# Attention transposes in a 16-stage kernel: TensorE replaced by squares of 32 on VectorE and an exchange through DRAM

## Chip, cores and metric

One core of one Trainium2 chip runs the whole kernel in one launch. The metric is device time in microseconds (us) of that core. Engines: TensorE (PE; PEld is its weight load), VectorE (DVE), ScalarE (ACT), GpSimd (POOL), and SyncE (SP), which issues all transfers (DMA).

## The reference, cut to what matters

Four layers run over 8 sequences of 256 tokens with 128 features, each layer a mixer ("attn") and a feed-forward part ("ffn"): stages 0 to 7, all in fp32. Only stages 4 and 6 are changed. Both are softmax attention; stage 6 has a learned selection of keys as an additive bias, stage 4 a causal mask with 16 heads. What both compute, per head:

```python
scores = jnp.einsum('bqhd,bkhd->bhqk', qq, kk) * scale
scores = scores + bias            # causal mask, stage 6: also the selection
probs = jax.nn.softmax(scores, axis=-1)
y = jnp.einsum('bhqk,bkhd->bqhd', probs, v)
```

Scores come with queries on partitions and keys along the row. The product with the values contracts over keys, so the probabilities must stand with keys on partitions: they have to be transposed, and this transposition is what the change touches.

## The kernel before

The tokens are cut into four chunks of 512 (`NC = 4`, two sequences each). A stage for one chunk, (s, c), is a task; `TASKS` gives three lanes, each with its own part (`ROOM` columns) of one SBUF tile, `arena`: lane 0 does chunk 0, lane 1 chunk 1, lane 2 chunks 2 and 3 in turn. The eight PSUM banks are shared. Weights of the stages share two tiles `W[0]` and `W[1]`; SP loads the weights of a later stage over those of an earlier one when all chunks are through with the latter (`OVER`, `stage_over`).

`stage_steps` names the steps of a stage, `PARTS` their parts by engine with planned lengths (P TensorE, A ACT, V DVE, G POOL, D SP). The order in which each engine goes through all its parts is written out by hand in a table, `TURNS`: a place number for every part of every step; where a part may run on one of two engines, a negative number means the second. `order_of_steps` sorts the parts by it and hands out the PSUM banks. Each engine then runs its list in that order and waits on semaphores where data or room is missing, so a part that is late holds everything behind it on its engine.

Attention in stages 4 and 6 goes in 8 units per task. A unit is four heads' (or two heads' two halves') scores for 256 queries, and its exponentials stand in a buffer `pexp` of 1536 columns, of which a task has two. Its steps, with `s` the stage:

- `s.ex`, twice a unit: TensorE makes scores in two banks; DVE adds the mask or bias, writes the result from the bank to `pexp` and reduces the row extreme (lines 2190 and 2192, 128 and 256 columns); ACT takes the exponential in place in `pexp` with the row sum.
- `s.nm`, twice: DVE takes the reciprocal of the sums (line 2198), POOL multiplies (lines 2565, 2566).
- `s.tr`, three times: TensorE transposes four squares of 128 x 128 into a bank (helper line 1220; all other matmuls have line 1216), and DVE (line 2204) or ACT (helper line 1668) evicts the bank to `third`.
- `s.pv`: TensorE multiplies the values with the transposed probabilities. In stage 6, `6.qk` and `6.v` make queries, keys and values per unit, and `6.o` projects.

`ew` and `er` (lines 1172, 1181, 1186) write expert shares to DRAM and spread them over partitions in the routed stages 1, 5 and 7; POOL scales hidden blocks by them (line 2513), of which four (stage 7: five) have room at a time (`HIDDEN`).

The removed step on TensorE, and the wait of the product on its three evictions:

```python
def transposes(b, srcs):
    for j, s in enumerate(srcs):
        ins = e.transpose(bank[b.i][:, j * 128:j * 128 + s.shape[0]], s, cst("ident"))
    ins.then_inc(full[b.i], 1)
...
for k in range(3):
    on.wait_ge(*emptied(u("T", f"{s}.tr", c, n * 3 + k)))
```

Of the kernel before, what the change touches and what calls it, by code (L numbers as in the profile page):

```python
# [37 lines left out]


# [17 lines left out]
def places(entries):  # L57
    at, out = 0, {}
    for name, n in entries:
# [38 lines left out]
         "2.h": "q", "6.ex": "q", "6.pv": "d"}  # L98
HOP = {"P": 0.25, "A": 0.15, "V": 0.15, "G": 0.15, "D": 2.0}
# [33 lines left out]
THIRDS = {1: 5, 4: 5, 6: 4}  # L133
HELD = {("0.dt", 0): [("b", 0, ("0.dc", 0, 0), 1, 1)], ("0.bc", 0): [("c", 0, ("0.ac", 3, 0), 1, 1)], ("0.ac", 0): [("Y", 0, ("0.y", 0, 0), 4, 1)], ("1.pv", 0): [("Y", 0, ("1.y", 0, 0), 8, 1)],
# [11 lines left out]
for _u in range(UNITS):  # L146
# [18 lines left out]
}  # L165
KINDS = sorted({k for e in EMITS.values() for k in e} | {"zc", "km_a", "km_v", "dA", "hc_v", "hc_g"})
# [35 lines left out]
def stage_steps(s, c):  # L202
# [6 lines left out]
    def attention(keys, vals):  # L209


        for u in range(UNITS + 2):
            if u < UNITS:
                needs = keys(u)
                if s == 1:
                    add("1.sc", u, *needs, *[("1.tr", 3 * u - 6 + k) for k in range(3) if u >= 2])
                    needs = [("1.sc", u)]
                for h in range(2):
                    n = 2 * u + h
                    add(f"{s}.ex", n, *needs, *([(f"{s}.tr", 3 * u - 6 + h), (f"{s}.tr", 3 * u - 4)] if u >= 2 else []))  # L220
                    add(f"{s}.nm", n, (f"{s}.ex", n))
            if 1 <= u <= UNITS:
                for k in range(3):
                    g = (u - 1) * 3 + k
                    halves = [(f"{s}.nm", 2 * u - 2 + h) for h in ((0,), (1,), (0, 1))[k]]
                    add(f"{s}.tr", g, *halves, *([(f"{s}.pv", (g - THIRDS[s]) // 3)] if g >= THIRDS[s] else []))
            if u >= 2:
                add(f"{s}.pv", u - 2, *[(f"{s}.tr", (u - 2) * 3 + k) for k in range(3)], *vals(u - 2),
                    *([(f"{s}.pv", u - 3)] if u >= 3 else []))
# [89 lines left out]
    if s == 4:  # L319
        add("4.vz")  # L320
        add("4.v", 0, ("4.vz", 0), ("4.c", 0, PREP))
        for i in range(16):
            add("4.qk", i, ("load", 0, PREP, 4), *([("4.ex", last_reader(i - 5))] if i >= 5 else []))
# [9 lines left out]
    if s == 6:  # L333
# [14 lines left out]
        for u in range(UNITS):  # L348
            add("6.o", u, ("6.pv", u), *([("6.o", u - 1)] if u else []))
# [10 lines left out]
def weight_steps():  # L360

    loads = [("load", s, 0, [need for q in OVER[s] for c in range(NC) for need in ([("f", 0, c, q)] if q else [("0.in", 1, c, 0), ("0.dt", 0, c, 0)])]
              + [("4.st", n, PREP, 0) for n in range(4) if s == 4]) for s in OVER]
    loads += [("4.l", 0, n, [("4.st", n - 2)] if n >= 2 else []) for n in range(4)] + [("4.k", 0, 0, [("4.l", 0)])]
# [3 lines left out]
        ("1.a", 1, 0, [("0.dt", 0, 0, 0)]), ("3.b", 3, 0, [("1.n", 0, 0, 1)]), ("4.b", 4, 0, [("load", 0)]), ("4.c", 4, 0, [("load", 0)]), ("6.b2", 6, 0, [("load", 0)])]  # L368
# [2353 lines left out]
```

## Time and profile before

| | before |
|---|---|
| runs | 1311.95, 1315.55, 1318.73 us (median 1315.55) |
| span of the profiled execution | 1314.2 us; no other time of it is given |
| TensorE busy | 1262.0 us (96%) |
| DVE, ACT, POOL busy | 927.8, 901.5, 777.6 us |
| mean granted TensorE clock | 0.975 of full speed |
| DMA | 66.74 MB |

The span goes from the first to the last instruction. A matmul's shown duration includes a tail in which the next one already runs, so what a group costs is read from its start to the start of the next.

### The profile page before, as it was taken

How to read it: one execution, taken by the hardware profiler on the slowest of the kernel's cores; microseconds unless marked ns; L12 is line 12 of the kernel's file. 1: busy time of each engine (PE TensorE's matmuls, PEld its weight loads, DVE VectorE, ACT ScalarE, POOL GpSimd, SP SyncE). 2: the span in 40 equal slices, each digit the busy share in tenths (PEclk: the TensorE clock that was granted, in tenths of full speed). 3: DMA queues.
4: the chain of work that ended last, by engine and by line, in shares of the span. 5: the costliest groups of instructions: out<-in, count | busy, mean ns of one | idle time of the engine just before them, and what ended most of it. 6: DMA issues, size and time to landing. Idle time of an engine off the chain costs nothing.

```text
span 1314.2 us, 25939 instructions
## 1 busy us (share of the span) xinstructions
PE 1262.0 (96%) x8634; PEld 888.8 (68%) x8634; DVE 927.8 (71%) x3613; ACT 901.5 (69%) x2507; POOL 777.6 (59%) x853
## 2 busy tenths in 40 slices
PE   8799689999998999999999999999999999999997
PEld 4355356668744777777776777777788877776665
DVE  5979988867768788767656454787597678655254
ACT  6848899968574898766867666376778758765231
POOL 2989987668457867575655855356524524433434
PEclk9769989999998999999999999999999999999999
DMA  8753000110061000111000101101200011002430
GB/s 284 203 131 95 9 1 2 58 58 2 1 197 34 1 2 2 58 73 30 37 2 2 65 1 68 65 2 66 84 3 2 1 62 29 1 1 66 112 98 24
DMA packets 26373, 66.74 MB, mean 51 GB/s; under 512 B 2945, under 2 KB 7809, under 8 KB 25473
## 3 DMA queue, kind: packets, MB, share of 16 engines
q1 hardware_dynamic: 26240, 65.10, 16.4%
q8 instruction: 69, 1.13, 0.3%
q14 instruction: 64, 0.52, 0.1%
HBM read 61.74 MB, written 3.34 MB: 50 GB/s over the span
## 4 chain that ended last, share of the span: by engine, by line
PE 82%; DVE 9%; ACT 4%; POOL 2%; issue 2%; POOLq 0%; DVEq 0%; ACTq 0%
PE bank L1216 71%; PE bank L1220 11%; DVE arena L2126 2%; ACT arena L1668 2%; DVE arena L1935 2%; ACT L1668 1%; DVE stats L1949 1%; DVE arena L2192 1%; DVE stats L1938 1%; POOL arena L2566 1%; ACT bank L1668 1%; DVE arena L2190 1%; ACT X L1668 0%; POOL stats L2489 0%; DVE arena L2204 0%
## 5 line engine op out<-in xcount | busy, mean ns | idle before, releaser
L1668 ACT ACTIVATE arena<-arena 128x256 f32<-128x256 f32 (+4 forms) x804 | 355.6, 447 | 31.8 <-DVE arena L2192 15.0
L1668 ACT ACTIVATE arena<-bank 128x512 f32<-128x512 f32 (+3 forms) x354 | 190.9, 570 | 199.4 <-PE bank L1216 125.0
L1216 PE MATMUL bank<-XT,W 128*128 128x512 f32 (+1 forms) x720 | 287.5, 534 | 0.4 <-DVE arena L2204 0.3
L1216 PEld LDWEIGHTS bank<-W,arena 128*128 128x128 f32 x1888 | 230.2, 193 | 41.1 <-issue 35.7
L2513 POOL TENSOR_TENSOR arena<-arena 128x512 f32<-128x512 f32 (+2 forms) x108 | 171.3, 1600 | 137.5 <-DVE arena L1935 55.1
L1216 PE MATMUL bank<-W,arena 128*128 128x128 f32 (+1 forms) x1888 | 239.1, 277 | 1.1 <-POOL arena L2513 0.7
L1216 PE MATMUL bank<-arena 128*32 128x128 f32 (+8 forms) x2864 | 222.2, 335 | 6.9 <-DVE arena L2192 4.1
L2565 POOL TENSOR_TENSOR arena<-arena 128x256 f32<-128x256 f32 x192 | 118.6, 618 | 169.6 <-DVE arena L2198 169.1
L2566 POOL TENSOR_TENSOR arena<-arena 128x512 f32<-128x512 f32 x192 | 201.0, 1047 | 0.0
L1216 PEld LDWEIGHTS bank<-arena 128*32 128x32 f32 (+4 forms) x2864 | 147.0, 151 | 79.6 <-issue 52.8
L1220 PE MATMUL bank<-CF,arena 128*128 128x128 f32 x1312 | 181.7, 277 | 8.7 <-POOL arena L2566 5.3
L1216 PEld LDWEIGHTS bank<-XT,W 128*128 128x128 f32 x720 | 128.7, 192 | 84.5 <-issue 77.9
L1220 PEld LDWEIGHTS bank<-CF,arena 128*128 128x128 f32 x1312 | 150.2, 142 | 51.8 <-issue 38.9
L1216 PE MATMUL bank<-arena,W 128*128 128x512 f32 (+3 forms) x388 | 163.5, 663 | 15.3 <-DVE arena L2126 8.0
L1668 ACT ACTIVATION_READ_ACCUMULATOR arena<-arena 128x1 f32 x768 | 146.3, 190 | 0.0
L1668 ACT ACTIVATE arena<-bank,W 128x512 f32<-128x512 f32 (+1 forms) x180 | 103.0, 618 | 49.0 <-PE bank L1216 36.2
L2204 DVE COPY arena<-bank 128x512 f32<-128x512 f32 x147 | 98.1, 683 | 48.8 <-PE bank L1220 47.8
L1216 PEld LDWEIGHTS bank<-arena,W 128*128 128x128 f32 (+1 forms) x388 | 56.6, 200 | 85.3 <-issue 64.0
L1668 ACT ACT_TABLE_LOAD x82 | 105.2, 1283 | 11.2 <-DVE arena L1935 3.3
L1935 DVE TENSOR_TENSOR arena<-bank,arena 128x512 f32<-128x512 f32 x98 | 65.3, 684 | 67.3 <-PE bank L1216 57.4
L2192 DVE CUSTOM_DVE_ANT_0 arena<-bank,CB 128x256 f32<-128x256 f32 x256 | 107.3, 419 | 0.0
L2190 DVE CUSTOM_DVE_ANT_0 arena<-bank,CB 128x128 f32<-128x128 f32 x256 | 73.0, 285 | 30.9 <-PE bank L1216 29.2
(153 smaller groups left out, 1693.6 us busy)
## 6 DMA issues: line engine op xcount, KB each, us to landing
arena<-rws SPq DMA_DIRECT2D x44, 512.0 KB, 5.7
arena<-rep SPq DMA_DIRECT2D x62, 256.0 KB, 5.4
arena<-rws SPq DMA_DIRECT2D x8, 384.0 KB, 10.9
W<-w SPq DMA_DIRECT2D x1, 2692.0 KB, 9.1
W<-w SPq DMA_DIRECT2D x1, 2316.0 KB, 8.3
W<-w SPq DMA_DIRECT2D x1, 2124.0 KB, 8.8
XT<-wkq SPq DMA_DIRECT2D x4, 512.0 KB, 5.1
W<-w SPq DMA_DIRECT2D x1, 2005.0 KB, 15.0
```

What stands on the lines that cost most here:

```text
L1216: return e.matmul(o, lhsT, rhs, start=start, stop=stop, skip_group_check=True)
L1220: ins = e.transpose(bank[b.i][:, j * 128:j * 128 + s.shape[0]], s, cst("ident"))
L1668: return e.activation(o, a, func, **kw)
L1935: return e.tensor_tensor(o, a, b, op)
L1938: return e.tensor_scalar(o, a, s1_, s2_, op0, op1) if op1 is not None else e.tensor_scalar(o, a, s1_, None, op0)
L2126: e.tensor_tensor_scan(h, bank[a.i][:, :], h, 0.0, ALU.mult, ALU.add).then_inc(done[a.i], 1)
L2190: e.tensor_tensor_reduce(px[:, j * 384:j * 384 + 128], bank[b.i][:, 0:128], bias[:, 0:128], -1.0, 3.4e38, ALU.add, ALU.min, nm[:, 2 * j:2 ...
L2192: e.tensor_tensor_reduce(px[:, j * 384 + 128:(j + 1) * 384], bank[b.i][:, 128:384], bias[:, 128:384], -1.0, 3.4e38, ALU.add, ALU.min, nm[: ...
L2204: e.tensor_copy(third(s, c, n), bank[b.i][:, :]).then_inc(done[b.i], 1)
L2513: e.tensor_tensor(h, h, w, ALU.mult).then_inc(has["gw"], 1)
L2565: e.tensor_tensor(px[:, :, 0:128], px[:, :, 0:128], rec[:, :, 0:1].to_broadcast([128, 2, 128]), ALU.mult)
L2566: e.tensor_tensor(px[:, :, 128:384], px[:, :, 128:384], rec[:, :, 1:2].to_broadcast([128, 2, 256]), ALU.mult).then_inc(has["pn"], 1)
```

## The change

For stages 4 and 6 (`SWAPPED`) the steps `s.tr` are replaced:

- `s.ex` keeps its scores in the bank: DVE writes the biased scores back into the bank. A new step `s.xp` holds the exponentials: ACT reads them from the bank and writes them to `pexp` in another order of columns (`exps`, `keys_of`): keys are grouped by k = key // 32, and 32 keys of all heads stand together. The bank is free after `s.xp`.
- `s.tv`, twice a unit: one DVE transpose in place over 4 x 192 columns, which turns every square of 32 x 32 on its own.
- `s.tw`: SP writes the buffer to DRAM (`xd`) in four transfers of 32 partitions, each cut in runs of 384 columns, so that the squares change places.
- `s.tx`: SP waits for these writes to land and reads 128 rows of 1536 columns back to a buffer `keyed`: two per task in stage 4, one in stage 6, which is free when the product `TURNED[s]` units before is done.
- `s.pv` waits for `s.tx`, and takes its moving operand in runs of 32 columns. `s.ex` and `s.xp` of a unit wait for `s.tx` of the unit two before, in place of `s.tr`.

The weights of stage 6 lie in three pieces (`SPREAD6`): `wq` and `wk`, then `wv` and biases, are loaded once stages 0, 2 and 3 are over, and `wp` and `bp` (`late`) once stage 4 is over; before, all came after stage 4. `6.qk`'s first part may run on ACT. Some buffers of stages 1, 4 and 6 change place. `TURNS` is new as a whole, for all stages: 3823 places in place of 3950.

```diff
+SPREAD6 = {"wq": (0, 0), "wk": (0, 1024), "wv": (1, WMAX - 24), "bq": (1, WMAX + 1000), "bk": (1, WMAX + 1008), "bv": (1, WMAX + 1016),
+           "wp": (0, 2071), "bp": (0, 3095)}
...
+    "1.tv": "V.90", "4.tv": "V.90", "6.tv": "V.90", "1.tw": "D1.4", "4.tw": "D1.4", "6.tw": "D1.4", "1.tx": "D.4", "4.tx": "D.4", "6.tx": "D.4",
...
+LATE = {f"{_s}.{_k}": _t for _s in (1, 4, 6) for _k, _t in (("tw", 2.0), ("tx", 3.5))}
...
+SWAPPED = (4, 6)
+TURNED = {1: 2, 4: 2, 6: 1}
...
+            if 1 <= u <= UNITS and s in SWAPPED:
+                for h in range(2):
+                    add(f"{s}.tv", 2 * u - 2 + h, (f"{s}.nm", 2 * u - 2 + h))
+                add(f"{s}.tw", u - 1, *[(f"{s}.tv", 2 * u - 2 + h) for h in range(2)])
+                add(f"{s}.tx", u - 1, (f"{s}.tw", u - 1), *([(f"{s}.pv", u - 1 - TURNED[s])] if u > TURNED[s] else []))
...
-OVER = {4: (0,), 5: (1,), 6: (4,), 7: (3, 5)}
+OVER = {4: (0,), 5: (1,), 6: (0, 2, 3), 7: (3, 5)}
...
+        K_AT = {1: (8736, 3072), 4: (7840, 9376), 6: (8800, 8800)}
...
+            w = px.rearrange("p (k x) -> p k x", k=4)
+            w = w[:, :, 96 * j + 32 * t:96 * j + 32 + 64 * t]
+            return w.rearrange("p k (w a) -> p k w a", a=32) if t and split else w
...
+            if s in SWAPPED:
+                y = keyed(s, c, u).rearrange("p (i w b) -> p w i b", i=4, b=32)
+                return y[:, 3 * j + 2] if kt else y[:, 3 * j:3 * j + 2]
...
+                elif name in ("1.tw", "4.tw", "6.tw"):
+                    on.wait_ge(*after("tv", f"{s}.tv", c, 2 * n))
+                    on.wait_ge(*after("tv", f"{s}.tv", c, 2 * n + 1))
+                    to = xd[2 * LANE[c] + n % 2].rearrange("(k a) (i x) -> a i k x", k=4, i=4)
+                    for i in range(4):
+                        e.dma_start(to[:, i], pexp(s, c, n)[32 * i:32 * i + 32, :].rearrange("p (k x) -> p k x", k=4)
+                                    ).then_inc(d_tw[LANE[c]][n % 2], 16)
+                elif name in ("1.tx", "4.tx", "6.tx"):
+                    on.wait_ge(d_tw[LANE[c]][n % 2], 4 * moved(s, c, n)[1])
+                    if n >= TURNED[s]:
+                        on.wait_ge(*summed(s, c, n - TURNED[s]))
+                    e.dma_start(keyed(s, c, n), xd[2 * LANE[c] + n % 2]).then_inc(moved(s, c, n)[0], 16)
+                elif name == "late":
+                    stage_over(4)
+                    e.dma_start(W[0][:, 2071:3223], ws[6][:, 3096:4248]).then_inc(d_w6, 16)
...
+                    if s in SWAPPED:
+                        on.wait_ge(*moved(s, c, n))
+                    else:
+                        for k in range(3):
+                            on.wait_ge(*emptied(u("T", f"{s}.tr", c, n * 3 + k)))
...
+                elif name in ("1.xp", "4.xp", "6.xp"):
...
+                        act(exps(s, c, unit, j, 0), keys_of(s, bank[b.i][:, 0:128]), ACT.Exp, bias=nm[:, 2 * j:2 * j + 1],
+                            scale=-1.0, accum_out=nm[:, 16 + 2 * j:17 + 2 * j])
...
+                            e.tensor_tensor_reduce(sc[:, 128:384], sc[:, 128:384], bias[:, 128:384], -1.0, 3.4e38, ALU.add, ALU.min,
+                                                   nm[:, 2 * j + 1:2 * j + 2]).then_inc(has["mx"], 1)
...
+                elif name in ("1.tv", "4.tv", "6.tv"):
+                    unit, h = n // 2, n % 2
+                    on.wait_ge(*after("pn", f"{s}.nm", c, n))
+                    x = pexp(s, c, unit).rearrange("p (k x) -> p k x", k=4)[:, :, 192 * h:192 * h + 192]
+                    e.transpose(x, x).then_inc(has["tv"], 1)
```

## Rows read from the trace of the kernel before

**Rows 1.** Page, part 1: busy us, share of the span, instructions

```profile
PE 1262.0 (96%) x8634; PEld 888.8 (68%) x8634; DVE 927.8 (71%) x3613; ACT 901.5 (69%) x2507; POOL 777.6 (59%) x853
```

**Rows 2.** Page, part 4: the chain that ended last, by engine

```profile
PE 82%; DVE 9%; ACT 4%; POOL 2%; issue 2%; POOLq 0%; DVEq 0%; ACTq 0%
```

**Rows 3.** Stretches: length, busy us by engine, granted clock, DMA share, GB/s

```profile
0.00:250.00 250.00, 217.84 (x1447) 125.72 (x1448) 209.94 (x660) 197.93 (x504) 186.13 (x160) 0.89 0.35 103
150.00:200.00 50.00, 39.63 (x416) 26.24 (x416) 44.19 (x215) 47.30 (x183) 41.54 (x48) 0.90 0.01 2
250.00:450.00 200.00, 190.53 (x1247) 129.07 (x1246) 149.16 (x485) 142.58 (x324) 133.19 (x129) 0.98 0.16 48
410.00:800.00 390.00, 384.50 (x2777) 282.08 (x2781) 263.33 (x1143) 289.30 (x893) 254.49 (x372) 0.99 0.07 23
862.00:1172.00 310.00, 309.51 (x2335) 244.17 (x2334) 227.39 (x1047) 225.87 (x721) 142.64 (x156) 1.00 0.08 26
```

**Rows 4.** TensorE in order of time, 1002 to 1017 us: start, us, group

```profile
1003.18 0.82 PE L1216 MATMUL bank<-W 64*128 64x128 f32 x8
1003.84 0.82 PE L1216 MATMUL bank<-arena 64*128 64x128 f32 x8
1004.59 1.13 PE L1216 MATMUL bank<-W,XT 128*128 128x256 f32 x4
...
1012.97 1.91 PE L1220 MATMUL bank<-CF,arena 128*128 128x128 f32 x16
1014.72 1.89 PE L1216 MATMUL bank<-XT,W 128*128 128x256 f32 x8
```

**Rows 5.** Groups by shape: busy us, mean ns of one, idle before

```profile
L1220 PE MATMUL bank<-CF,arena 128*128 128x128 f32 x1312 | 181.7, 277 | 8.7 <-POOL arena L2566 5.3 <-ACT arena L1668 1.9 <-DVE arena L2192 1.1
L1668 ACT ACTIVATE arena<-arena 128x256 f32<-128x256 f32 x384 | 190.8, 497 | 0.0
L1668 ACT ACTIVATE arena<-bank 128x512 f32<-128x512 f32 x318 | 180.4, 594 | 196.3 <-PE bank L1216 124.4 <-PE bank L1220 70.5
L2192 DVE CUSTOM_DVE_ANT_0 arena<-bank,CB 128x256 f32<-128x256 f32 x256 | 107.3, 419 | 0.0
L2204 DVE COPY arena<-bank 128x512 f32<-128x512 f32 x147 | 98.1, 683 | 48.8 <-PE bank L1220 47.8
L1935 DVE TENSOR_TENSOR arena<-arena 128x384 f32<-128x384 f32 x8 | 8.5, 1066 | 0.3
L1668 ACT ACTIVATE arena<-bank 128x256 f32<-128x256 f32 x16 | 5.9, 367 | 0.0
L1941 DVE SCALAR_TENSOR_TENSOR bank<-bank,arena 128x512 f32<-128x512 f32 x4 | 2.8, 699 | 0.1
```

**Rows 6.** Transfers: out<-in, issuing queue, count, KB each, median us from issue to landing

```profile
arena<-rws SPq DMA_DIRECT2D x44, 512.0 KB, 5.7
...
W<-w SPq DMA_DIRECT2D x1, 2124.0 KB, 8.8
XT<-wkq SPq DMA_DIRECT2D x4, 512.0 KB, 5.1
...
gs<-XT SPq DMA_DIRECT2D x4, 256.0 KB, 2.2
...
W<-w SPq DMA_DIRECT2D x1, 962.0 KB, 8.0
...
W<-w SPq DMA_DIRECT2D x1, 654.0 KB, 5.5
```

**Rows 7.** One line's issues on SP: issue ns min/median/max, first and last start

```profile
L1196 SPq DMA_DIRECT2D gs<-XT x4: 326/329/592, 71.5 to 136.0; - x4
```

More of the change, by code:

```diff
@@ L215, in attention @@
                 if s == 1:
-                    add("1.sc", u, *needs, *[("1.tr", 3 * u - 6 + k) for k in range(3) if u >= 2])
+                    if s in SWAPPED:
+                        add("1.sc", u, *needs, *([("1.tx", u - 2)] if u >= 2 else []))
+                    else:
+                        add("1.sc", u, *needs, *[("1.tr", 3 * u - 6 + k) for k in range(3) if u >= 2])
                     needs = [("1.sc", u)]
@@ L227, in attention @@
             if u >= 2:
-                add(f"{s}.pv", u - 2, *[(f"{s}.tr", (u - 2) * 3 + k) for k in range(3)], *vals(u - 2),
+                moved = [(f"{s}.tx", u - 2)] if s in SWAPPED else [(f"{s}.tr", (u - 2) * 3 + k) for k in range(3)]
+                add(f"{s}.pv", u - 2, *moved, *vals(u - 2),
                     *([(f"{s}.pv", u - 3)] if u >= 3 else []))
@@ L322, in stage_steps @@
         for i in range(16):
-            add("4.qk", i, ("load", 0, PREP, 4), *([("4.ex", last_reader(i - 5))] if i >= 5 else []))
+            add("4.qk", i, ("load", 0, PREP, 4), *([("4.ex", last_reader(i - 5) - k) for k in (0, 2)] if i >= 5 else []))
         attention(lambda u: [("4.v", 0)] + [("4.qk", u // 2 * 4 + k) for k in range(4)], lambda u: [("4.v", 0)])
@@ L348, in stage_steps @@
         for u in range(UNITS):
-            add("6.o", u, ("6.pv", u), *([("6.o", u - 1)] if u else []))
+            add("6.o", u, ("6.pv", u), ("late", 0, PREP, 6), *([("6.o", u - 1)] if u else []))
         add("6.x", 0, ("6.b2", 0, PREP))
@@ L360, in weight_steps @@
 def weight_steps():
-    loads = [("load", s, 0, [need for q in OVER[s] for c in range(NC) for need in ([("f", 0, c, q)] if q else [("0.in", 1, c, 0), ("0.dt", 0, c, 0)])]
+    loads = [("load", s, 0, [need for q in OVER[s] for c in range(NC) for need in ([("f", 0, c, q)] if q else [("0.e", 0, c, 0)] if s == 6 else [("0.in", 1, c, 0), ("0.dt", 0, c, 0)])]
               + [("4.st", n, PREP, 0) for n in range(4) if s == 4]) for s in OVER]
+    loads += [("late", 6, 0, [("f", 0, c, 4) for c in range(NC)])]
     loads += [("4.l", 0, n, [("4.st", n - 2)] if n >= 2 else []) for n in range(4)] + [("4.k", 0, 0, [("4.l", 0)])]
@@ L744, in order_of_steps @@
                 y.open -= 1
-                y.since = max(y.since, end + HOP[g])
+                y.since = max(y.since, end + HOP[g] + LATE.get(x.name, 0.0))
     return order, uses
@@ L808, in network @@
         counts = count_results(order)
+        queries_v = {(name, c, n) for name, _, c, n, _ in order["V"] if name == "6.qk"}
         bank = [ctx.enter_context(nc.psum_tensor(f"bank{i}", [128, 512], F32)) for i in range(8)]
@@ L819, in network @@
         d_l, d_g = [sem(f"d_l{n}") for n in range(4)], [sem(f"d_g{n}") for n in range(4)]
+        d_tx = [[sem(f"d_tx{lane}_{i}") for i in range(2)] for lane in range(LANES)]
+        d_tw = [[sem(f"d_tw{lane}_{i}") for i in range(2)] for lane in range(LANES)]
+        d_w6 = sem("d_wp6")
         d_wr = [sem(f"d_wr{c}") for c in range(NC)]
@@ L1423, in _ @@
                     on.wait_ge(*emptied(u("b", f"{s}.v", c)))
[L1424 to L1425 removed]
+                    if s in SWAPPED:
+                        on.wait_ge(*moved(s, c, n))
+                    else:
+                        for k in range(3):
+                            on.wait_ge(*emptied(u("T", f"{s}.tr", c, n * 3 + k)))
                     for kt in range(2):
@@ L1434, in _ @@
                     on.wait_ge(*emptied(u("b", "6.v", c, n)))
-                    for k in range(3):
-                        on.wait_ge(*emptied(u("T", "6.tr", c, n * 3 + k)))
+                    if s in SWAPPED:
+                        on.wait_ge(*moved(s, c, n))
+                    else:
+                        for k in range(3):
+                            on.wait_ge(*emptied(u("T", "6.tr", c, n * 3 + k)))
                     for i in range(2):
@@ L1809, in _ @@
                     ins.then_inc(has["km_a"], 1)
+                elif name in ("1.xp", "4.xp", "6.xp"):
+                    unit, h = n // 2, n % 2
+                    nm = small(s, c, unit)
+                    if s == 4:
+                        on.wait_ge(*after("nm", "4.ex", c, n))
+                    if unit >= 2:
+                        on.wait_ge(*after("rec", f"{s}.nm", c, n - 4))
+                        on.wait_ge(*moved(s, c, unit - 2))
+                    for j in (2 * h, 2 * h + 1):
+                        b = u(f"S{j}", "1.sc", c, unit) if s == 1 else u(f"S{j % 2}", f"{s}.ex", c, n)
+                        on.wait_ge(*after("mx", f"{s}.ex", c, n, 2 - 2 * (j % 2)))
+                        act(exps(s, c, unit, j, 0), keys_of(s, bank[b.i][:, 0:128]), ACT.Exp, bias=nm[:, 2 * j:2 * j + 1],
+                            scale=-1.0, accum_out=nm[:, 16 + 2 * j:17 + 2 * j])
+                        act(exps(s, c, unit, j, 1, True), keys_of(s, bank[b.i][:, 128:384]), ACT.Exp, bias=nm[:, 2 * j + 1:2 * j + 2],
+                            scale=-1.0, accum_out=nm[:, 17 + 2 * j:18 + 2 * j]).then_inc(done[b.i], 1)
                 elif name in ("1.ex", "4.ex", "6.ex"):
@@ L1913, in _ @@
                     act(head0(c, 1, 1), bank[b.i][:, 256:512], ACT.Identity, bias=wt(6, "bk")[:, 0:1]).then_inc(done[b.i], 1)
+                elif name == "6.qk" and p == 0 and (name, c, n) not in queries_v:
+                    b, m = u("b", name, c, n), unit_of(6, n)[1]
+                    on.wait_ge(*after("bq8", "6.a", PREP))
+                    if n >= 2:
+                        on.wait_ge(*filled(u("S1", "6.ex", c, 2 * n - 3)))
+                    on.wait_ge(*filled(b))
+                    for i in fresh6(n):
+                        x = 2 * m + i
+                        ins = act(q6(c, n)[:, i * 256:(i + 1) * 256], bank[b.i][:, i * 256:(i + 1) * 256], ACT.Identity,
+                                  bias=pre[:, 80 + x:81 + x], scale=0.125)
+                    ins.then_inc(done[b.i], 1)
                 elif name == "6.qk":
@@ L2196, in _ @@
                     nm = small(s, c, unit)
-                    on.wait_ge(*after("ex", f"{s}.ex", c, n))
+                    if s in SWAPPED:
+                        for j in range(2):
+                            on.wait_ge(*emptied(u(f"S{2 * h + j}", "1.sc", c, unit) if s == 1 else u(f"S{j}", f"{s}.ex", c, n)))
+                    else:
+                        on.wait_ge(*after("ex", f"{s}.ex", c, n))
                     e.reciprocal(nm[:, 24 + 4 * h:28 + 4 * h], nm[:, 16 + 4 * h:20 + 4 * h]).then_inc(has["rec"], 1)
@@ L2554, in _ @@
                     on.wait_ge(*emptied(u("c", "4.v", c)))
-                    for j in range(2):
-                        on.wait_ge(*emptied(u(f"S{j}", name, c, n)))
+                    if s in SWAPPED:
+                        on.wait_ge(*after("mx", name, c, n))
+                    else:
+                        for j in range(2):
+                            on.wait_ge(*emptied(u(f"S{j}", name, c, n)))
                     own(e.tensor_tensor(n2, n2, r, ALU.subtract))
@@ L2718 @@
     gs = nc.dram_tensor("gs", (128, 2048), F32).ap()
-    network(nc, aps["x"], [aps[f"w{s}"] for s in range(8)], aps["wkq"], aps["cf"], aps["cb"], rep, rws, gs, out)
+    xd = nc.dram_tensor("xd", (2 * LANES, 128, 1536), F32).ap()
+    network(nc, aps["x"], [aps[f"w{s}"] for s in range(8)], aps["wkq"], aps["cf"], aps["cb"], rep, rws, gs, xd, out)
     r = run_bass_kernel_spmd(nc, [arrays], core_ids=[0])
```

127 lines of the change are left out of this document (93 added, 34 removed), and 482 rows, old and new, of tables (EMITS, PARTS, TURNS).

## Prediction

> **What bounds the kernel now.** I read the page's first part, then the chain that ended last, then stretches, then single groups. TensorE is busy for 1262.0 of 1314.2 us, DVE and ACT for 71% and 69% [rows 1], and the chain runs on TensorE for 82% of the span [rows 2]. The stretches say where the other 52.2 us are: 32.2 in the first 250 us, 9.5 in the next 200, and next to nothing in the stretches that hold stages 4 and 6: 384.5 of 390 us and 309.5 of 310 [rows 3]. So in the stages that the change rewrites, TensorE is the limit now, and a step taken off it is worth its own time as long as nothing else becomes late. One row warns: from 150 to 200 us DVE is busy for 44.2 of 50 us and ACT for 47.3, and TensorE only for 39.6, at a granted clock of 0.90 [rows 3]. At that load the engines around TensorE do hold it up.
>
> **What is removed from TensorE.** Per stage and chunk, 24 pieces of four transposes go; for two stages and four chunks that is 192 pieces, 768 transposes. Sixteen of them in a row started at 1012.97 and the next group at 1014.72 [rows 4]: 1.75 us, 0.109 each, 0.4375 a piece, 84.0 us in all. The group's mean share gives 181.7/1312 = 0.138 each [rows 5], 106 us; that counts the pipelined tail of each group, under which the next group already runs, so I take 84.0. The written order changes array shape more often than before: I count 411 changes of form between successive TensorE steps, against 363. The same eight matmuls took 0.66 us until the next group of their own form and 0.75 before a change to the full array [rows 4]: 0.09 a change, 48 more, +4.3 us. The attention products read their moving operand in runs of 32 elements. No row has that; matmuls of other strides show nothing extra, so I take nothing, and doubling would cost 64 products of about 1 us.
>
> **What moves to other engines.** The evictions of those pieces go: by the signs in the old order DVE does 93 and ACT 99, at 0.683 and 0.594 us [rows 5], 63.5 and 58.8 us. DVE gets 128 transposes of 768 elements. No row has one; a 512-element eviction takes 0.683 and a 256-element operation 0.419 [rows 5], 1.03 ns an element, so 0.95 us, 122 us in all. The dearest nearest row, 384 elements with both sides in the arena at 1.066 [rows 5], would make it 2.13; the cheapest end is 0.68. I take 0.95, as the chain of elements is what both bank rows agree on. The score reductions now write into their bank: 512 elements into a bank cost 0.699, into the arena 0.683 [rows 5], 512 reductions, +8 us at most. ACT's exponentials read the bank instead of the arena: 256 elements take 0.367 from a bank without the sum, 0.497 from the arena with it [rows 5]; between nothing and -60 us, I take nothing. The new order hands 24 query evictions of stage 6 (0.683 us each) from DVE to ACT; in sum DVE goes from 928 to about 978 us. In the stage 6 stretch DVE is at 227.4 us [rows 3]; less 36 evictions (24.6) and those 24 (16.4), plus 64 transposes (60.8) and 4 for banks, it is 251 us in a stretch that shrinks to about 284: 88%, the very load of the warning row. The banks of scores are held longer, through the exponentials; the 192 banks of the removed pieces are free to cover it, and I charge nothing.
>
> **The exchange.** Each of 64 units writes 768 KB to DRAM in four transfers and reads 768 KB back in one. SP issues a write in about 0.33 us [rows 7] and 256 KB land 2.2 us later [rows 6], so the writes take 1.3 + 2.2 = 3.5 us at best; at worst four queue behind one another, 4 x 2.2 + 0.3 = 9.1. The read back: 512 KB take 5.1 to 5.7 us, 654 KB 5.5, 962 KB 8.0, 2124 KB 8.8 [rows 6]. The ends are 5.1 and 8.0; on the line from 654 to 2124 KB 768 KB would be 5.8, on that to 962 KB 6.4, and I take 6.0. About 10 us after the second transpose of a unit, then, its product may start, where before a TensorE piece and an eviction took just over 1 us. What hides it is other TensorE work of the three lanes. I counted it in the new order: TensorE pieces between the read's place in the order and the product that needs it. One product has 3, ten have 4, thirteen have 5, six have 6, six have 7 and 28 have more. A piece is worth (1262.0 - 84.0)/1081 = 1.09 us. With a read of 6.0 us, three pieces leave 2.7 us uncovered, four 1.64 and five 0.55: 2.7 + 16.4 + 7.1 = 26.3 us of waiting. With 5.1 it is 9.2, with 8.0 it is 85. The waits of SP stand in one line: a read waits for its writes to land, and the next lane's writes, or the spreading of expert weights (`er`, 5.7 us itself), queue behind it. What is late there is POOL's scaling of hidden blocks, which has four or five blocks of cover.
>
> A rule on such transfers stands beside this. The Trainium skill (DMA: Bandwidth & Descriptors, Anatomy of one DMA) gives a fixed 2.0 us plus bytes over 436,000 per us. For a 512 KB transfer that is 3.2 us, where the row has 5.7 [rows 6], so the trace disagrees. By that rule the read would be an estimated 3.8 us, only the product behind three pieces would wait, and the sum would come to about 1236.
>
> **Stage 6's weights.** They leave in two early transfers and one late one, from behind stages 0, 2 and 3 instead of behind stage 4. Nothing to gain by itself: TensorE is full in that stretch [rows 3]. It lets lanes 0 and 1 begin stage 6 before lane 2 has done stage 4, which spreads stage 6's DVE load; I cost it at nothing, since before, stage 5 of lane 2 already filled TensorE there.
>
> **New order elsewhere.** All places are rewritten, the first 250 us too, with 32.2 us idle [rows 3]. I know no sign for it and take none; 10 us either way are in the range.
>
> **Sum.** 1314.2 - 84.0 + 26.3 + 4.3 = 1260.8 us of span. The profile gives no other time of its execution than the span, which lies 1.35 us under the median of the runs, 1315.55; so about 1262.
>
> **The rivals.**
> - *TensorE stays full.* The read lands in 5.1 us or its cover is larger than the count: 1314.2 - 84.0 + 4.3 and 0 to 9 of waits, 1235 to 1245. For it speaks that the lanes are hardly late on one another now. Against it: 30 of the 64 products have six pieces of cover or fewer. The rule on transfers above would lead here too.
> - *DVE becomes the limit of stage 6.* At 1.4 us a transpose its load there is 251 + 29 = 280 us; at the share of 0.88 that the warning row shows, the stretch takes 318 instead of 284, and stage 4, where DVE has 263 of 390 us [rows 3], nothing more. That is +34, about 1296, and ACT's and TensorE's waits on it show instead of waits on transfers. With a clock of 0.90 in half of the stretch, as in that row, up to 15 more. The point where it begins is about 0.95, my own value.
> - *The exchange costs more than the transposes did: slower.* At 8.5 us for the read the counts give 5.2 + 10 x 4.1 + 13 x 3.05 + 6 x 2.0 + 6 x 0.9 = 103 us of waiting, 1314.2 - 84.0 + 103 + 4.3 = 1337.5, so 1339. It decides from a read of about 7.9 us on, which is the 962 KB row's 8.0 [rows 6]. For it: two lanes' transfers run together, and the written rows are only 1.5 KB long. Against it: reads four times as large take 8.8 us, and transfers fill 0.07 and 0.08 of these stretches now [rows 3].
>  A rule speaks for this side. The Trainium skill (VectorE: DVE Perf Modes, Rules for kernel authors) sends a 128 x 128 transpose to TensorE where a bank as target will do, and keeps DVE's for squares of 32; what it leaves out is which engine is full, and here the row has TensorE at 309.5 of 310 us.
> - *The gain is given back and nothing shows.* TensorE has 84 us less work, and its waits grow by as much: reads between 7.4 and 7.9 us. 1309 to 1322.
>
> **How the numbers follow.** Half a per cent, 6.6 us, is about what a measurement of this kernel can tell from no change. The forecast, 1245 to 1285, has 0.48; TensorE full 0.12; DVE as limit 0.22; the exchange dearer 0.13; given back 0.05. Faster is 0.48 + 0.12 + 0.22 = 0.82. The range leaves out the larger part of the slower rival and the lowest edge of the first: 1230 to 1318. The likeliest time is 1262; the faster cases' own range is 1230 to 1305.
>
> **What would show it.** TensorE's busy time near 1180 us, its 128 x 128 transposes down from 1312 by 768. Idle time before the products of stages 4 and 6, released by a transfer, near 26 us; reads at about 6 us. DVE's transposes at 0.95 us. If TensorE's idle time is released by DVE or by ACT in stage 6, the second rival holds. If the reads take 8 us or more and TensorE waits over 80 us for them, I am wrong on the sign; if a busy TensorE hardly falls, the 0.109 us is wrong.

## The result, and the profile after

The changed kernel took 1354.62 us (median of four runs, 1350.95 to 1356.35), beside 1317.14 us for the kernel before on the same chip: a ratio of 1.0291, interval [1.0258, 1.0324], slower by 2.9%. The profiled execution has a span of 1351.5 us and a mean granted clock of 0.952, where before had 0.975.

The page of the kernel after, parts 1 and 4 (as [rows 1, 2]):

```profile
PE 1220.6 (90%) x7866; PEld 819.5 (61%) x7866; DVE 978.8 (72%) x3616; ACT 858.0 (63%) x2459; POOL 776.8 (57%) x851
...
PE 52%; DVE 19%; DMA 8%; ACT 7%; POOL 5%; issue 4%; SPq 4%; POOLq 0%; DVEq 0%; ACTq 0%
```

The 768 instructions are gone from TensorE (8634 to 7866), and DVE is busy for 51 us more, ACT for 43 less [rows 1]. Yet TensorE is idle for 131 us instead of 52, and of the chain, 82% TensorE before [rows 2], it holds 52%; DVE, the transfers and the other engines hold the rest.

The same kernel by stretches (columns as in [rows 3]):

```profile
0.00:250.00 250.00, 209.62 (x1272) 120.92 (x1273) 195.66 (x562) 187.48 (x438) 175.38 (x145) 0.88 0.35 103
250.00:450.00 200.00, 183.00 (x1305) 119.97 (x1304) 155.81 (x537) 144.63 (x370) 128.26 (x122) 0.95 0.17 48
450.00:700.00 250.00, 230.44 (x1547) 158.29 (x1547) 191.63 (x783) 174.22 (x579) 159.96 (x247) 0.97 0.44 132
700.00:950.00 250.00, 234.41 (x1499) 165.75 (x1498) 177.70 (x754) 158.88 (x457) 152.78 (x171) 0.98 0.52 157
```

Two things are to be seen. In the middle TensorE is no longer full: idle for 20 us of 250 and 16 of 250, where before 5.5 of 390 and 0.5 of 310 were idle [rows 3]. And TensorE is behind early: in the first 450 us, nearly all of them stages that the change does not rewrite, it gets through 2577 matmuls, where the kernel before got through 2694 [rows 3].

Groups by shape of the kernel after (columns as in [rows 5]):

```profile
L1768 ACT ACTIVATION_READ_ACCUMULATOR arena<-bank,arena 128x1 f32 x512 | 108.4, 212 | 0.0
L2333 DVE STREAM_TRANSPOSE arena<-arena 128x768 f32<-128x768 f32 x128 | 121.7, 963 | 16.2 <-POOL arena L2716 15.4
...
L1309 PE MATMUL bank<-CF,arena 128*128 128x128 f32 x544 | 79.5, 285 | 15.1 <-POOL arena L2720 6.2 <-ACT arena L1768 5.8 <-DVE arena L2065 1.5
L2322 DVE CUSTOM_DVE_ANT_0 bank<-bank,CB 128x256 f32<-128x256 f32 x128 | 59.4, 464 | 0.0
...
L2322 DVE DVE_READ_ACCUMULATOR2_ANT arena<- 128x1 f32 x256 | 35.9, 140 | 0.0
```

Its transfers, and then its waits (waiting group, releaser, us in total, times, longest):

```profile
xd<-arena SPq DMA_DIRECT2D x256, 192.0 KB, 3.4
arena<-xd SPq DMA_DIRECT2D x64, 768.0 KB, 5.2
```

```profile
PE bank L1305 <- ACT arena L1768: 37.7, 39, 5.5
PE bank L1305 <- DMA arena<-xd: 18.0, 8, 5.8
...
PEld bank L1305 <- DMA arena<-xd: 12.4, 6, 6.2
...
ACT arena L1768 <- DMA arena<-xd: 38.5, 15, 6.7
...
SPq L1269 <- DMA xd<-arena: 101.7, 40, 9.3
```

The matmuls of the products wait 18.0 us for the read back, where the forecast had 26.3. The 12.4 us of their weight loads are not to be added: 10.4 of them lie inside the 18.0 (the longest of each, 5.8 and 6.2 us, end together at 659.89 us). So the wait that the forecast priced was smaller than forecast, and the 92 us between its 1262 and the measured 1354 lie elsewhere. The experiments therefore take the change apart.

### The profile page after: what moved, and what is told of

Read it like the earlier page. It is cut to its first block, busy times and chain, and to the rows that moved or that the text cites. A ratio compares the mean times of both kernels' runs of the same rounds, so it can differ in the third digit from the quotient of the medians.

```text
span 1351.5 us, 24679 instructions
## 1 busy us (share of the span) xinstructions
PE 1220.6 (90%) x7866; PEld 819.5 (61%) x7866; DVE 978.8 (72%) x3616; ACT 858.0 (63%) x2459; POOL 776.8 (57%) x851
## 4 chain that ended last, share of the span: by engine, by line
PE 52%; DVE 19%; DMA 8%; ACT 7%; POOL 5%; issue 4%; SPq 4%; POOLq 0%; DVEq 0%; ACTq 0%
PE bank L1305 49%; ACT arena L1768 5%; DMA arena<-xd 4%; DMA xd<-arena 4%; SPq L1263 3%; PE bank L1309 3%; DVE arena L2333 2%; DVE arena L2062 2%; DVE bank L2322 2%; DVE arena L2253 2%; DVE arena L2587 1%; ACT L1768 1%; DVE bank L2320 1%; DVE stats L2065 1%; DVE arena L2580 1%
## 5 line engine op out<-in xcount | busy, mean ns | idle before, releaser
L1768 ACT ACTIVATE arena<-bank,arena 128x128 f32<-128x128 f32 (+1 forms) x512 | 208.0, 427 | 95.4 <-DMA arena<-xd 38.5
L1305 PEld LDWEIGHTS bank<-W,arena 128*128 128x128 f32 x1888 | 232.3, 195 | 45.8 <-issue 38.5
L1768 ACT ACTIVATE arena<-bank 128x512 f32<-128x512 f32 (+3 forms) x263 | 140.9, 563 | 168.7 <-PE bank L1305 137.6
L1305 PE MATMUL bank<-arena,W 128*128 128x512 f32 (+2 forms) x388 | 165.9, 676 | 20.6 <-DVE arena L2253 11.5
L1768 ACT ACTIVATE arena<-arena 128x128 f32<-128x128 f32 (+4 forms) x292 | 130.5, 450 | 11.2 <-DVE arena L2062 7.4
L2716 POOL TENSOR_TENSOR arena<-arena 128x512 f32<-128x512 f32 x128 | 134.2, 1048 | 0.0
L2333 DVE STREAM_TRANSPOSE arena<-arena 128x768 f32<-128x768 f32 x128 | 121.7, 963 | 16.2 <-POOL arena L2716 15.4
L1768 ACT ACTIVATION_READ_ACCUMULATOR arena<-bank,arena 128x1 f32 x512 | 108.4, 212 | 0.0
L1305 PE MATMUL bank<-XT,arena 128*128 128x128 f32 (+1 forms) x512 | 96.3, 335 | 5.3 <-ACT arena L1768 5.3
L1309 PE MATMUL bank<-CF,arena 128*128 128x128 f32 x544 | 79.5, 285 | 15.1 <-POOL arena L2720 6.2
L1309 PEld LDWEIGHTS bank<-CF,arena 128*128 128x128 f32 x544 | 63.3, 146 | 42.2 <-issue 30.8
```

The source lines that it names most:

```text
L1305: return e.matmul(o, lhsT, rhs, start=start, stop=stop, skip_group_check=True)
L1768: return e.activation(o, a, func, **kw)
L2333: e.transpose(x, x).then_inc(has["tv"], 1)
L2716: e.tensor_tensor(px[:, :, :, 32:96], px[:, :, :, 32:96], rec[:, :, 1:2].unsqueeze(3).to_broadcast([128, 2, 4, 64]), ALU.mult).then_inc(ha ...
```

## The experiments

My theory after the result was that the exchange costs more than the waits of the products show. The rivals were the new order by itself, and DVE. Each run was timed in three rounds beside the kernel before on the same chip. There were several chips, on which the kernel before took 1314.73 to 1317.79 us; the ratios allow for that, differences between two rows' times do not. All times in one table, in the order of the ladder that they make; every row but the first and the last leaves out part of the work:

| order | scores reduced into | DVE transposes | exchange | us | ratio to before, interval |
|---|---|---|---|---|---|
| kernel before | arena | TensorE's | none | 1317.14 | 1 |
| old | arena | no | no | 1245.57 | 0.9466 [0.9436, 0.9495] |
| old, weights in pieces | arena | no | no | 1248.63 | 0.9483 [0.9455, 0.9511] |
| new, weights in pieces | arena | no | no | 1292.64 | 0.9839 [0.9809, 0.9869] |
| new, pieces | banks | no | no | 1305.02 | 0.9912 [0.9891, 0.9934] |
| new, pieces | banks | yes | no | 1314.93 | 0.9987 [0.9971, 1.0003] |
| kernel after | banks | yes | yes | 1354.62 | 1.0291 [1.0258, 1.0324] |

**The old order without transposes.** The edit, against the kernel before (the products read `CF`):

```diff
-                    add(f"{s}.tr", g, *halves, *([(f"{s}.pv", (g - THIRDS[s]) // 3)] if g >= THIRDS[s] else []))
+                    if s == 1:
+                        add(f"{s}.tr", g, *halves, *([(f"{s}.pv", (g - THIRDS[s]) // 3)] if g >= THIRDS[s] else []))
```

> The kernel before, in its own order, without the transposes of stages 4 and 6 and their evictions; the products take a constant tile as their moving operand, so the output is not the reference's. Theory 'the 84 us are there': 1315 - 84 = about 1231, 1222 to 1245. Rival 'TensorE's work was hidden or something else fills its place': above 1260. The span says what the removed work was worth by itself in the old order.

Measured: 1245.57 us, 15 above what was expected. The 768 transposes and their evictions are worth 70 us (5.3%), of the 84.0 of the forecast. The page of this run, whose span is 1248.9 us:

```profile
PE 1183.0 (95%) x7866; PEld 808.1 (65%) x7866; DVE 869.1 (70%) x3520; ACT 850.0 (68%) x2408; POOL 776.5 (62%) x853
```

TensorE is busy for 79 us less than before [rows 1], close to the price. But it was idle for 52 us before and is for 66 here: 14 us of what was taken off came back as idle time.

**The new order without exchange, and without DVE's transposes too.** Against the kernel after:

```diff
-                y = keyed(s, c, u).rearrange("p (i w b) -> p w i b", i=4, b=32)
+                y = CF[:, 0:1536].rearrange("p (i w b) -> p w i b", i=4, b=32)
+                elif name in ("4.tw", "6.tw", "4.tx", "6.tx"):
+                    continue
-                        on.wait_ge(*moved(s, c, n))
+                        on.wait_ge(*after("tv", f"{s}.tv", c, 2 * n + 1))
```

> The changed kernel with DVE's transposes but without the transfers; products and exponentials wait for the DVE transposes, and the products read a constant tile, so the output is not the reference's. Theory 'exchange' (products wait for the read back, and ACT's exponentials wait for the buffer it holds): 1250 to 1275. Rival 'DVE's 122 us of transposes are the bound': 1320 to 1350, near the changed kernel. Rival 'order': the same as without the DVE transposes plus 10 or less.

> The changed kernel without its transfers and without DVE's transposes; products and exponentials wait for the normalisation only, and the products read a constant tile, so the output is not the reference's. What is left is the same work as in the old order without transposes, in the new order, with the weights in three pieces and the scores kept in their banks. Theory 'exchange': within 15 us of the old order without transposes, about 1240. Rival 'the new order is itself worse': 1270 or more, with TensorE idle for DVE and ACT also where stage 4 has not begun.

Measured: 1314.93 and 1305.02 us. Both miss what my theory asked for (1250 to 1275, and about 1240); the second bears out the rival that the new order is itself worse. The exchange costs 1354.62 - 1314.93 = 39.7 us, DVE's transposes 9.9. The rest of the loss, from 1245.57 to 1305.02, is in neither: the same work as in the run before this one, in the new order with scores held in banks, takes 59 us more.

**Which part of those 59 us.** Two runs of one program, with the reductions writing to the arena as before, once with the new table of places and once with the old (`SWAPPED = ()`, no step `tr` in stages 4 and 6):

```diff
-SWAPPED = (4, 6)
+SWAPPED = ()
-                    add(f"{s}.tr", g, *halves, *([(f"{s}.pv", (g - THIRDS[s]) // 3)] if g >= THIRDS[s] else []))
+                    if s == 1:
+                        add(f"{s}.tr", g, *halves, *([(f"{s}.pv", (g - THIRDS[s]) // 3)] if g >= THIRDS[s] else []))
```

> The new order and the weights in three pieces, without transfers and without any transpose in stages 4 and 6 (the products read a stretch of constants, so the output is not the attention's), as in the run without both; but the score reductions write to the arena again and their banks are free as soon as DVE has read them, instead of after ACT's exponentials. The old order without transposes took 1245.6 us, the new one with banks held 1305.0. If the held banks cost the 59 us, this run takes 1245 to 1260, and TensorE's waits for ACT's reads of banks fall from 29.9 us to under 10. If the order itself (with the weights in pieces) costs them, it takes 1295 to 1310 and TensorE's idle time stays in the same stretches, with other releasers. Half and half, 1265 to 1290, would say that both matter.

> The program of the run with the new order and the scores in the arena (1292.6 us), with stage 6's weights in three pieces, but every step at its place of the old order; without transposes and without exchange. If the order of the steps is what costs the 47 us, this run takes 1243 to 1250, like the old program without transposes (1245.6). If the weights in pieces or their places cost part of it, it lies above 1255.

Measured: 1292.64 and 1248.63 us. They differ in the table of places alone, and so the table costs 44 us. The table holds more than the order: its signs also say which engine evicts a bank (see the pages of the two below). The weights in three pieces and the moved buffers cost nothing that can be told (1245.57 against 1248.63, with overlapping intervals). Scores reduced into and held in banks cost 1305.02 - 1292.64 = 12.4 us (10 by the ratios); this step also has the exponentials read from the bank and written in the new order of columns, and the products read runs of 32. In it DVE's busy time grows by 16.9 us, from 854.6 (in the pages below) to the 871.5 of

```profile
PE 1205.4 (92%) x7866; PEld 811.6 (62%) x7866; DVE 871.5 (67%) x3488; ACT 857.2 (66%) x2459; POOL 776.0 (60%) x851
```

The shown durations grow by more, near 47 us over 512 reductions and the reads of their sums, but a read overlaps the operation behind it. A read takes 140 ns (above), and before

```profile
L2192 DVE DVE_READ_ACCUMULATOR2_ANT arena<- 128x1 f32 x384 | 31.8, 83 | 0.0
```

The stretches of the two, the new order first (busy us and count of TensorE in the second and third place):

```profile
0.00:250.00 250.00, 209.69 (x1272) 121.03 (x1273) 195.67 (x560) 187.33 (x438) 175.26 (x145) 0.88 0.35 103
250.00:450.00 200.00, 183.02 (x1305) 119.89 (x1304) 155.85 (x537) 144.60 (x371) 128.15 (x122) 0.95 0.17 48
450.00:700.00 250.00, 241.59 (x1693) 169.36 (x1693) 165.45 (x825) 192.20 (x632) 172.22 (x274) 1.00 0.10 33
700.00:950.00 250.00, 247.60 (x1610) 179.25 (x1609) 155.29 (x746) 172.29 (x470) 151.61 (x155) 1.00 0.12 40
950.00:1100.00 150.00, 138.06 (x1042) 103.05 (x1042) 102.89 (x555) 107.28 (x395) 68.48 (x85) 0.99 0.02 4
```

```profile
0.00:250.00 250.00, 215.05 (x1476) 126.33 (x1477) 212.70 (x666) 201.56 (x513) 190.25 (x164) 0.92 0.35 103
250.00:450.00 200.00, 190.57 (x1238) 128.53 (x1238) 148.91 (x489) 142.46 (x327) 132.46 (x130) 0.97 0.17 48
450.00:700.00 250.00, 242.52 (x1756) 168.21 (x1754) 167.25 (x827) 194.36 (x636) 170.33 (x265) 0.99 0.08 28
700.00:950.00 250.00, 244.65 (x1623) 182.17 (x1622) 169.23 (x822) 162.34 (x496) 149.37 (x156) 1.00 0.13 45
950.00:1100.00 150.00, 148.75 (x1101) 113.31 (x1100) 105.19 (x518) 106.34 (x371) 72.87 (x90) 1.00 0.07 21
```

Count the matmuls, which are the same in both runs. After 450 us the new order has done 2577, the old 2714; after 950 us 5880 and 6093; after 1100 us 6922 and 7194. Of the 272 that it is behind in the end, 137 were lost in the first 450 us, which hold little but stages 0 to 3, whose work is untouched. At the 6.7 a microsecond that the new order does from 450 to 1100 us (4345 in 650 us), 272 are an estimated 41 us, about the whole difference. A count is a rough measure, as the two have not done the same matmuls by a given time. The busy times of the stretches say the same of the start: in the first 450 us TensorE is idle for 57.3 us in the new order and for 44.4 in the old.

The pages of the two, new order (span 1290.4 us) and old (1243.9):

```profile
PE 1201.0 (93%) x7866; PEld 811.8 (63%) x7866; DVE 854.6 (66%) x3488; ACT 872.1 (68%) x2459; POOL 775.5 (60%) x851
```

```profile
PE 1176.8 (95%) x7866; PEld 806.8 (65%) x7866; DVE 868.4 (70%) x3520; ACT 849.4 (68%) x2408; POOL 776.2 (62%) x853
```

Of the 46.5 us between these spans 22.3 are idle time of TensorE (89.4 against 67.1) and 24.2 are longer busy time for the same 7866 matmuls, at a granted clock of 0.966 against 0.977; the shown tail of a matmul counts into busy time too. The waits for ACT differ most between the two. New order, TensorE and its weight loads:

```profile
PE bank L1479 <- ACT arena L1942: 18.6, 25, 4.1
...
PEld bank L1479 <- ACT arena L1942: 24.7, 25, 2.5
```

Old order, the same two groups:

```profile
PE bank L1479 <- ACT arena L1942: 6.2, 7, 1.8
...
PEld bank L1479 <- ACT arena L1942: 11.9, 15, 2.3
```

TensorE's matmuls wait 12.4 us longer for ACT's results in the arena (those of the weight loads either overlap these or pass while matmuls run). ACT has more to do in the new order: the table gives it 51 more instructions and 23 us more of work, and DVE 32 fewer and 14 us less. Whether the places or this shift of work between the two engines costs the time, and which of the moves, was not tested.

**DVE's transposes in the old order.** The old order, pieces, and DVE's 128 transposes in place where TensorE's stood:

```diff
+                    if s != 1:
+                        add(f"{s}.tv", n, (f"{s}.nm", n))
-                        on.wait_ge(*after("pn", f"{s}.nm", c, 2 * n + 1))
+                        on.wait_ge(*after("tv", f"{s}.tv", c, 2 * n + 1))
```

> The same in the old order, with DVE's 128 transposes of 768 elements added in place at the places where TensorE's transposes stood, and the products waiting for them; no exchange (so the output is not the attention's). In the new order the transposes cost 10 us (1305.0 to 1314.9). If DVE is a limit that the new order had room for, they cost more here: 20 us and over. If they go beside TensorE's work, 5 to 12 us: 1250 to 1258, and then a faster kernel than before would need only an exchange that is covered.

Measured: 1285.83 us, 0.9775 [0.9733, 0.9817], 37 us more than without them. In this kernel's waits TensorE is released by the transposes (line 2519) themselves:

```profile
PE bank L1489 <- DVE arena L2519: 14.5, 9, 4.5
...
PEld bank L1489 <- DVE arena L2519: 9.5, 6, 2.4
```

So the new order seems to buy something: 10 us for the transposes in place of the 37 that they cost where the products stand right behind them (there with the scores in the arena). It pays 44 us for that. It also shows that the rows of the table are not prices by themselves: what a step costs depends on the order that it is put into.

**Which wait of the exchange.** Three runs with all transfers, in which first the buffer of the exponentials is free after the write, then the products wait only for DVE (and read `CF`), then both:

```diff
-                        on.wait_ge(*moved(s, c, unit - 2))
+                        on.wait_ge(*written(s, c, unit - 2))
```

```diff
-                        on.wait_ge(*moved(s, c, n))
+                        on.wait_ge(*after("tv", f"{s}.tv", c, 2 * n + 1))
```

> The changed kernel whole, but ACT's exponentials wait until a unit's squares are written to DRAM instead of until they are read back; the write of the next unit into the same place in DRAM waits for the read. Theory 'the wait of the exponentials on the read back stops ACT and then TensorE': ACT's 46 us of waits for transfers fall by half or more, and the time by 15 to 35 us, to 1320 to 1340. Rival 'products waiting for the read back' or 'order': no change, 1348 to 1356.

> The changed kernel with all its transposes and transfers, but the attention products read a stretch of constants and wait only for DVE's transposes; the two last evictions into the buffers wait for the transfers (the output is not the attention's). Without transfers the same took 1314.9 us, the whole kernel 1354.6. If the exchange costs its 38 us through the products that wait for the read back, this run takes 1315 to 1325. If the transfers cost it by what they do to others (SP's queue, the buffers that come free late, DVE and ACT slowed by traffic), it takes 1340 to 1353.

> Both waits on the exchange are taken away at once: the products read a stretch of constants and wait only for DVE's transposes, and the exponentials wait for a buffer's write out, not for its read back (the two last evictions into the buffers, and SP itself, still wait for the transfers; the output is not the attention's). All transfers stay. Each wait alone taken away left 1348.8 and 1352.1 us of 1354.6, and TensorE or ACT waited elsewhere for the same transfers. If the 38 us of the exchange are its delay, met at one of the two places whichever is open, this run takes 1315 to 1325. If they are traffic (slower engines, DMA issue on SP), it takes 1340 to 1350.

Measured: 1352.14 us (1.0268 [1.0245, 1.0292]), 1348.81 (1.0254 [1.0219, 1.0289]) and 1336.77 (1.0163 [1.0144, 1.0181]). My theory that the exponentials' wait is the one that counts fell with the first run: ACT no longer waits for the read back there, and the time falls by 2.5 us. The products' wait alone fell with the second: 3.7 thousandths of the time, 5 us. Both intervals overlap that of the kernel after, so neither wait alone is worth anything that can be told. Both together give 17 us, which is clear of the noise. By the times, either wait by itself is enough to hold the delay, and the one that is left stays or grows: with the exponentials free the products' matmuls wait 19.0 us (18.0 in the kernel after), and with the products free ACT waits longer than its 38.5:

```profile
ACT arena L1768 <- DMA arena<-xd: 43.4, 15, 6.7
```

Two more runs ask what the remaining part is: SP no longer waits for a unit's writes before it issues the read back (which fetches other data); and, all waits in place, a quarter of the bytes in the same number of transfers.

```diff
-                    on.wait_ge(d_tw[LANE[c]][n % 2], 4 * moved(s, c, n)[1])
-                    e.dma_start(keyed(s, c, n), xd[2 * LANE[c] + n % 2])
+                    e.dma_start(keyed(s, c, n), ws[6][:, 0:1536])
```

```diff
-                        e.dma_start(to[:, i], pexp(s, c, n)[32 * i:32 * i + 32, :].rearrange("p (k x) -> p k x", k=4)
+                        e.dma_start(to[:, i, 0], pexp(s, c, n)[32 * i:32 * i + 32, 0:384]
```

> As the run in which neither products nor exponentials wait for the read back (1336.8 us), but the read back fetches another matrix of DRAM of the same size, so that SP no longer waits in line until a unit's writes have landed (117 us of such waits in that run). The bytes and the number of transfers stay. If what is left of the exchange, 22 us, is SP's line (later writes, weights and reads queued behind that wait), this run takes 1315 to 1322. If it is the traffic itself, or POOL's weights that arrive late because of it, 1330 to 1340.

> The changed kernel with every wait and the same number of transfers, but each write moves one of its four blocks of 1.5 KB rows, and each read back fills 32 partitions instead of 128 (the products read a stretch of constants; the output is not the attention's). A write then moves 48 KB instead of 192 KB, a read 192 KB instead of 768 KB. If the delay of the transfers sets the cost, the run gains what the shorter landing gives: with reads of 3 us instead of 5.2 and writes of 2.2 instead of 3.4, 3.4 us less on each unit's way, some 1320 to 1330. If the number of steps in the chain and SP's line set it, 1345 to 1355.

Measured: 1331.80 us (1.0128 [1.0090, 1.0166]), where the remaining traffic was to show 1330 to 1340, and 1317.19 us (1.0009 [0.9993, 1.0026]), below the 1320 to 1330 expected. The transfers of the run with a quarter of the bytes:

```profile
xd<-arena SPq DMA_DIRECT2D x256, 48.0 KB, 1.6
arena<-xd SPq DMA_DIRECT2D x64, 192.0 KB, 2.7
```

With landings of 1.6 and 2.7 us instead of 3.4 and 5.2, 4.3 us less on a unit's way, the exchange costs 2 to 3 us, all its steps, waits and issues included. So the cost is the bytes: their delay at two places, 17 us; what queues behind SP's wait for its own writes, some 5, with overlapping intervals; and 17 more (1331.80 - 1314.93) that remain when nobody but the last evictions of a stage waits for the bytes. In the run without SP's wait the spreads of expert weights land later and POOL waits for them longer than without exchange (34.7 us):

```profile
POOL arena L2679 <- DMA arena<-rws: 47.4, 9, 12.9
...
arena<-rws SPq DMA_DIRECT2D x44, 512.0 KB, 6.6
```

They landed in 6.0 us without the exchange. POOL's wait alone proves little, as it is 49.6 us in the kernel before. The evictions that still wait show with 6.9 us on ACT and 2.4 on DVE. Whether the 17 us are such transfers, these evictions or something else was not separated.

## Why the prediction was wrong

It said 1262 us and faster; it is 1354 and slower. The measured steps, as differences of the table's ratios times 1316 us, each good to about 5 us: -70 for the transposes, +2 for the weights in pieces, +47 for the order, +10 for the banks, +10 for DVE's transposes, +40 for the exchange. They sum to +39. They are steps of one ladder; in another order of steps each could weigh otherwise.

- *What is removed, 84.0 us.* The price of 0.109 us held: TensorE loses 768 instructions and, in the old order, 79 us of busy time (1183.0 left; the sign named was near 1180, and the kernel after has 1220.6). Of the span it loses 70. The step that failed, by 14 us, is that a TensorE with less to do stays as full as it was. The 4.3 us for changes of form were not measured by themselves. Taking nothing for moving operands in runs of 32 was right: 391 and 273 ns for 256 and 128 columns in the new order without transposes, 389 and 273 in the old, where they are read in one piece.
- *New order elsewhere: "I know no sign for it and take none; 10 us either way".* This step failed most: +44 to +47 us, shown by two runs that differ in the table of places alone. About half of what they lose lies in the first 450 us. There the profile before has TensorE at 217.84 of 250 us and 190.53 of 200 [rows 3], an old order that was worth having. The two tables of places (`TURNS`) already showed a difference to ask about: in the old one stage 4 of chunk 0 begins at place 1295 and stage 0 of chunk 3 at 1136, in the new at 1454 and 994, so lane 2 was moved ahead and lane 0 back. That this move is what costs the time was not tested. I treated an unknown of the whole span as one of the 32 idle microseconds.
- *The exchange, 26.3 us.* The landing times were near (5.2 us for the read, 6.0 assumed; 3.4 for a write, 2.2 assumed), and the products' wait was too large, 26.3 for 18.0, so the sum's only term for the exchange erred to the dear side. The step that failed is that the products are the only ones to wait. The exponentials of the unit after the next (`s.xp`; in the kernel `s.ex` does not wait for `s.tx`) wait for the same read back to leave their buffer, 38.5 us of ACT's time, and taking away one of the two waits alone gained nothing that can be told. These two waits are 17 of the 40 us; some 17 others come from the bytes by a way that stays open.
- *DVE's transposes, 0.95 us and hidden.* Measured 0.963. Of their 121.7 us, 10 show in the time in the new order and 37 in the old, so it is the new order that hides nearly all.
- *Banks held longer: "I charge nothing".* 10 to 12.4 us measured, together with dearer reductions: a reduction of 256 columns into its bank takes 464 ns against 419 [rows 5], and DVE's busy time grows by 16.9 us, twice the "+8 us at most". How much of the cost is this and how much the banks held longer was not separated.
- *The rivals.* "The exchange costs more" has the right sign by the wrong mechanism: it asked for reads of 7.9 us and some 100 us of products' waits, and the reads take 5.2 and the waits are 18.0. DVE as the limit of stage 6 did not come about: 10 us. No rival was about the order, which by itself took two thirds of the gain.
- *The clock.* It stands in one rival and not in the sum. The 7866 matmuls show 1176.8 us of busy time at a granted clock of 0.977 in the old order with pieces, and 1220.6 at 0.952 in the kernel after; the mean lies between the two levels of 1.2 and 2.4 GHz. In the stretches above, the clock is 0.88 where TensorE is busy for 210 of 250 us and 1.00 where it is for 248. Idle time came with longer matmuls (half of the 46.5 us of the order, above), by which a wait would cost more than its own length; no run took the two apart.

Of the rules that stood beside the prediction, the Trainium skill's fixed part plus bytes (DMA: Bandwidth & Descriptors, Anatomy of one DMA) gives an estimated 3.8 us for the 768 KB read, and the trace has 5.2; for the 192 KB write an estimated 2.5, and the trace has 3.4. The Trainium skill has this rule from transfers that GpSimd issues, and SyncE issues these, so it does not state it for them. The Trainium skill's advice to leave transposes of 128 x 128 to TensorE where a bank will do as target (VectorE: DVE Perf Modes, Rules for kernel authors) points the way that the times went, though not by the price of DVE's instruction alone: the squares of 32 cost 10 us in the new order and 37 in the old, and the exchange that they need 40.

No version that beats the kernel before came out of this with its full work. The old order with DVE's transposes, at 1285.83 us, leaves 31 us for an exchange that it does not hold; what the exchange costs in the old order was not run. An order that keeps the old first 450 us and makes room later was not tried.

## What to carry to other kernels

When a change comes with a rewritten order, cost the order first, as a step of its own: run the old work in the new order, or count instructions done by a given time, before pricing the edit that it serves. A longer way from producer to consumer (here a transpose, a write and a read in place of a transpose and an eviction) must be charged at every place that waits for its end, the reuse of the buffer as well as the use; here removing one of two such waits gained nothing clear, and removing both 17 us. Waits of an engine and of its weight loads are not added before one has looked whether they are the same time. And on a full engine, work taken off is worth its time only while nothing around it is late: here 84 us were 70 in the old order, and then 109 us had to be paid for it.

## What the runs showed of the hardware

- DVE's add and reduce into the PSUM bank that it reads took 464 ns for 256 columns and 303 to 312 for 128, where the same into SBUF takes 419 and 284; the read of its sum behind it took 140 ns instead of 83, though that sum is written to SBUF in both. The read overlaps what follows it: DVE's busy time grew by 16.9 us over 512 reductions, not by the 47 of the shown durations.
- ACT's exponential read from a bank instead of SBUF, and written in runs of 32 columns, took 481 ns instead of 497 (256 columns), and the read of its sum 212 instead of 190.
- Matmuls that read their moving operand in runs of 32 columns took 391 ns (256 columns) and 273 (128), against 389 and 273 in one piece.
- Writes, four in a row, landed 1.6 us (48 KB each) and 3.4 us (192 KB each) after their issue; reads landed after 2.7 us (192 KB) and 5.2 (768 KB). With the DMA engines busy for about half of the time (0.44 and 0.52), DVE's transpose was not slower: 963 ns with the exchange and 964 without.
